# Cross maxima of two heads at once, in the two 64-row halves of the array

## The chip, the core and the metric

One core of a Trainium2 chip runs the whole program. Its engines are TensorE (PE, with PEld for its weight loads), VectorE (DVE), ScalarE (ACT), GpSimd (POOL) and SyncE (SP, which here only issues DMAs). The metric is the device time of one execution in microseconds. The kernel before takes 4889.64 us (median of three runs, 4889.48 to 4889.67).

## The reference

The input is 16 sequences of 512 tokens with 256 channels, and for each a context of 1601 rows with 128 channels. Per sequence the reference computes

- a layer norm of x, then attention with 16 heads of 16 channels: causal attention of the 512 queries on the 512 own keys, and, with other projections, attention of 512 queries on the 1601 context keys; the two outputs are added, projected, scaled by tanh of a gate and added to x;
- a second layer norm, a shared SwiGLU block, and a mixture of 32 experts, of which each token takes the best 4 with a capacity per expert; again gated and added.

Both softmaxes are taken in full: exp of the scaled scores divided by its sum. A softmax may subtract any number from a row of scores first. The kernel subtracts a bound on the row's maximum, and the change is in how that bound is found.

## The kernel before, in words

**Stages.** One program per engine, synchronised by counting semaphores. A prologue P prepares sequence 0; then a part F, fourteen parts M and a part L, one for each of the 16 sequences; then X, the experts and a merge. A part goes through 68 slots of two steps each (136 steps): 2 halves of the 16 heads (`ch`), in each 2 groups of four heads (`v`), in each 13 context tiles and 4 own tiles of up to 128 keys. The group number is g = 2 ch + v.

**One step.** `scores` (lines 456 to 468) multiplies the keys of a tile with the queries of two heads into two of three PSUM banks; ACT takes the exponential (L662); after the second step `weighted` (L489) multiplies four heads' probabilities with their values, 32 output columns of the array for each head, in float32. Between them stand the items that the planner has put into this step.

**Stacks.** Queries and keys are split into three bfloat16 pieces (high, middle, low). `qst[g]` and `kst[g]` hold, for four heads side by side, six blocks of 16 rows: block r holds piece `QP[r]` of the queries and piece `KP[r]` of the keys, so that one product over 96 rows gives six products of pieces. Two more rows (96 and 97) hold the shift that is subtracted; the keys have ones there. SP fills a stack with six DMAs for each of three kinds of piece (`q`, `ck0`, `ck3`; L1233), each for 16 rows of all four heads.

**Maxima.** The shift of group g+1 is found while group g is worked on. Items `own` (L561, L562) and `cross` (L545) each multiply 128 queries with up to 512 keys over 96 rows into one bank of a ring of four; `rest` (L552) does the last 66 context keys for four query tiles of one head. For a group there are 16 `own`, 48 `cross` and 4 `rest`. DVE reduces each bank to its row maximum (L849): the own ones into `mc`, the others into `pmx`. `whole` (L854) reduces `pmx` further, `shift` (L567) transposes the result, ACT and DVE split it in two bfloat16 rows `mr`, and SP writes these into the query stack (L1310). The first scores of the next group wait for this write.

**Order.** `plan` deals the items with fixed places first, then `fill` spreads a group's maxima over 34 steps by costs. In a step, the items of `DEFERRED` (projections, values, `shift`) come last. Each item that needs a bank takes the next of the ring (`Plan`); PE waits for the earlier reader of that bank (`take`, L450), and DVE or ACT for the item's product. PE, DVE, ACT and SP each go through the steps in order, and what an engine waits for holds all that stands behind it on this engine. Part of DVE's work for a deferred item (`second`) is done in the following step.

Of the kernel before, what the change touches and what calls it, by code (L numbers as in the profile page):

```python
# [100 lines left out]
RB, SB = 4, 3  # L101
# [50 lines left out]
def plan(kind):  # L152
# [54 lines left out]
    return [sorted(here, key=lambda it: it[0] in DEFERRED) for here in out]  # L207
# [3 lines left out]
BANKS = {"trans": 1, "split": 1, "value": 1, "own": 1, "cross": 1, "rest": 1, "shift": 1, "outproj": 1, "router": 1,  # L211
# [5 lines left out]
class Plan:  # L217


    def __init__(self, kind):  # L220
        self.kind, self.items = kind, plan(kind)
        self.bank, self.turn, self.number, self.uses = {}, {}, {}, [0] * RB
        n = 0
        for here in self.items:
            for it in here:
                for i in range(BANKS.get(it[0], 0)):
                    self.bank[it, i], self.turn[it, i], self.number[it, i] = n % RB, self.uses[n % RB] + 1, n + 1
                    self.uses[n % RB] += 1
                    n += 1
        self.entries = n  # L230
# [5 lines left out]
def build_attention(nc, B, x, ctx_t, w, scr, stacks, wall, table):  # L236
    tokens, cap, stride, groups, dump = limits(B)
    QP, KP = (0, 0, 1, 1, 0, 2), (0, 1, 0, 1, 2, 0)
    KR = D * len(QP)
# [3 lines left out]
    with ExitStack() as ctx:  # L243
# [85 lines left out]
        tab, tmp = (s.rearrange("p (k c) -> p k c", c=NC2) for s in (tab, tmp))  # L329
        gates_of = lambda part: (act_x, sig_x) if part.kind == "X" else (act_t, sig_t)  # L330
# [18 lines left out]
        freed = [event(f"freed{k}", **{kind: p.uses[k] for kind, p in PLANS.items()}) for k in range(RB)]  # L349
# [19 lines left out]
        setup = event("setup", P=4)  # L369

        oned = event("oned", 16, P=8)
        tabled = event("tabled", X=29)
# [23 lines left out]
        stacked = [event(f"stacked{g}", 12 * 16, **loads[g]) for g in range(4)]  # L396
        stacked_rest = [event(f"stacked_rest{g}", 6 * 16, **loads[g]) for g in range(4)]
# [18 lines left out]
        def read(eng, part, it, i=0, **how):  # L416

            p = PLANS[part.kind]
            eng.wait_ge(freed[p.bank[it, i]], part, p.turn[it, i], **how)
# [4 lines left out]
        def free_of(part, it, i=0):  # L424
            return freed[bank_of(part, it, i)].sem
# [21 lines left out]
        def pe_program(eng):  # L447
            pe = Engine(eng, spare["pe"])

            def take(part, it, i=0):  # L450

                k, turn = PLANS[part.kind].bank[it, i], PLANS[part.kind].turn[it, i]
                pe.wait_ge(freed[k], part, turn - 1)
                return pm[:, k, :]
# [15 lines left out]
            def weighted(part, n):  # L470
# [10 lines left out]
                if n == 0:  # L481
                    for k in range(RB):
                        pe.wait_ge(freed[k], part, 0)
# [10 lines left out]
            def item(part, it):  # L494
# [46 lines left out]
                elif what == "cross":  # L541
                    g, j, qt, of = it[1:]
                    dst = take(part, it)
                    pe.wait_ge(stacked_rest[g], part, load_no(part, g))
                    eng.matmul(dst, qst[g][0:KR, j, 128 * qt:128 * qt + 128],  # L545
                               kst[g][0:KR, j, T + 512 * of:T + 512 * of + 512], start=True, stop=True).then_inc(ring.sem, 1)
                elif what == "rest":
                    g, j = it[1:]
                    dst = take(part, it)
                    pe.wait_ge(stacked_rest[g], part, load_no(part, g))  # L550
                    for qt in range(NQ):
                        mm = eng.matmul(dst[:, 66 * qt:66 * qt + 66], qst[g][0:KR, j, 128 * qt:128 * qt + 128],  # L552
                                        kst[g][0:KR, j, T + TC - 66:T + TC], start=True, stop=True)
                        if qt == NQ - 1:
                            mm.then_inc(ring.sem, 1)
                elif what == "own":
# [3 lines left out]
                    pe.wait_ge(stacked[g], part, load_no(part, g))  # L560
                    eng.matmul(dst[:, 0:n], qst[g][0:KR, j, T + 128 * qt:T + n], kst[g][0:KR, j, 0:n], start=True, stop=False)  # L561
# [78 lines left out]
            pe.wait_ge(setup, start, 4)  # L640
# [11 lines left out]
        def act_program(eng):  # L652
# [92 lines left out]
            act.wait_ge(setup, start, 4)  # L745
            run(start)
            run(Part("F", 0, B - 2))
# [8 lines left out]
        def dve_program(eng):  # L756
# [72 lines left out]
            def item(part, it):  # L829
# [9 lines left out]
                elif what in ("cross", "rest", "own"):  # L839
                    g, j = it[1:3]  # L840
                    full(dve, part, it)
                    src = pm[:, bank_of(part, it), :]
                    if what == "cross":
                        dst = pmx[:, j, it[3], it[4]:it[4] + 1]
                    elif what == "rest":
                        dst, src = pmx[:, j, :, 3], src[:, 0:66 * NQ].rearrange("p (q n) -> p q n", q=NQ)
                    else:
                        dst, src = mc[g % 2][:, 8 * j + 4 + it[3]:8 * j + 5 + it[3]], src[:, 0:128 * (it[3] + 1)]
                    eng.tensor_reduce(dst, src, AX.X, ALU.max).then_inc(free_of(part, it), 1)  # L849
                elif what == "whole":  # L850
                    g = it[1]
                    for last in max_items(g)[0][-RB:]:
# [157 lines left out]
            start = Part("P", 0, B - 2)  # L1010
            item(start, ("stats1",))
# [7 lines left out]
            dve.wait_ge(setup, start, 4)  # L1019
# [9 lines left out]
        def pool_program(eng):  # L1029
# [154 lines left out]
            pool.wait_ge(setup, start, 4)  # L1184
# [19 lines left out]
        def sp_program(eng):  # L1204
            sp = Engine(eng, spare["sp"], alone=True)

            def item(part, it):
# [14 lines left out]
                elif what == "stack":  # L1222
# [8 lines left out]
                    sp.wait_ge(wrote[i], part, 0 if ch else 2 if kind == "ck3" else 1)  # L1231
                    for r, src in enumerate(parts):
# [469 lines left out]
```

## Time and profile before

| | |
|---|---|
| median of three runs | 4889.64 us |
| profiled execution | 4880.23 us, its span 4878.4 us |
| PE busy | 4346.8 us, 89% |
| DVE busy | 3531.7 us, 72% |
| ACT busy | 2695.4 us, 55% |
| POOL busy | 1646.7 us, 34% |
| granted TensorE clock, mean | 0.961 of full speed |

The 40 slices of the span, each digit a tenth of the slice (9 is 90% or more):

```profile
PE   5999999999999999999999999999999995588882
DVE  5788777787878787878787877878877773244443
ACT  1665656565655566565656565656565653344441
PEclk7999999999999999999999999999999998799996
```

The attention of the 16 sequences fills the slices from the second to the thirty-third. PE's busy time contains the ends of its pipelined products, which are modelled, so that a busy PE isn't one at its peak. An M part lasts about 250 us; the part that the rows below are taken from begins at 2099.90 us and ends at 2350.26 us.

### The profile page before, as it was taken

What the parts mean: (1) busy time and instruction counts of PE and PEld (TensorE: products, weight loads), DVE (VectorE), ACT (ScalarE), POOL (GpSimd) and SP (SyncE); (2) the same over time, 40 slices, a digit from 0 to 9 for tenths busy, and PEclk for the clock granted to TensorE, in tenths of its full rate; (3) what the DMA queues carried; (4) which work ended last, traced back from release to release, by engine and by line L of the source; (5) the groups of instructions that cost most, each with busy time, mean ns of one, the idle gap of its engine ahead of it and who ended that gap; (6) DMA issues with size and microseconds to landing.
All of it is one profiled execution on the core that took longest, in us unless ns stands there. A gap on an engine that the chain in (4) does not pass through costs nothing. (4 is left out here: it accounts for less than half of the span.)

```text
span 4878.4 us, 75159 instructions
## 1 busy us (share of the span) xinstructions
PE 4346.8 (89%) x25317; PEld 1903.2 (39%) x25317; DVE 3531.7 (72%) x7733; ACT 2695.4 (55%) x5523; POOL 1646.7 (34%) x2163
## 2 busy tenths in 40 slices
PE   5999999999999999999999999999999995588882
PEld 2333333334333433333333333333333332477771
DVE  5788777787878787878787877878877773244443
ACT  1665656565655566565656565656565653344441
POOL 1122323232323232323232222323232314388883
PEclk7999999999999999999999999999999998799996
DMA  5353545454534344544444434444444443888888
GB/s 118 68 92 71 108 82 106 78 111 81 102 79 101 76 104 81 109 83 108 83 104 86 99 83 102 84 100 88 98 93 98 94 96 118 181 150 150 150 151 243
DMA packets 363501, 513.24 MB, mean 105 GB/s; under 512 B 64124, under 2 KB 227820, under 8 KB 363176
## 3 DMA queue, kind: packets, MB, share of 16 engines
q1 hardware_dynamic: 272592, 385.16, 37.5%
q0 software_dynamic: 87728, 115.39, 13.3%
q10 hardware_dynamic: 2856, 8.52, 0.4%
q8 instruction: 183, 3.00, 0.3%
q14 instruction: 142, 1.16, 0.1%
HBM read 288.49 MB, written 201.27 MB: 100 GB/s over the span
## 5 line engine op out<-in xcount | busy, mean ns | idle before, releaser
L662 ACT ACTIVATE prob<-scores 128x512 f32<-128x512 f32 (+3 forms) x4352 | 2151.0, 561 | 1321.9 <-PE scores L467 1290.6
L849 DVE TENSOR_REDUCE pmx<-ring 128x1 f32<-128x512 f32 (+1 forms) x3328 | 1997.7, 660 | 187.4 <-PE ring L545 176.7
L467 PE MATMUL scores<-stacks 98*128 98x512 bf16 (+3 forms) x4352 | 1270.7, 369 | 66.6 <-ACT prob L662 37.6
L489 PE MATMUL outs<-prob,vt 128*32 128x512 f32 x8704 | 1096.7, 576 | 13.7 <-POOL prob L1051 12.7
L545 PE MATMUL ring<-stacks 96*128 96x512 bf16 x3072 | 985.8, 390 | 86.1 <-DVE pmx L849 77.2
L467 PEld LDWEIGHTS scores<-stacks 98*128 98x128 bf16 (+1 forms) x4352 | 338.2, 99 | 1242.3 <-ACT prob L662 716.2
L849 DVE TENSOR_REDUCE mc<-ring 128x1 f32<-128x128 f32 (+3 forms) x1024 | 438.7, 480 | 148.6 <-PE ring L562 115.6
L1573 POOL DMA_INDIRECT scratch_sums<-e_yo,e_tok x320 | 495.9, 1550 | 118.8 <-issue 87.8
L1051 POOL TENSOR_SCALAR_AFFINE_SELECT prob<-prob 128x512 f32<-128x512 f32 x256 | 167.9, 656 | 1074.7 <-ACT prob L662 1072.2
L545 PEld LDWEIGHTS ring<-stacks 96*128 96x128 bf16 x3072 | 303.0, 99 | 508.1 <-DVE pmx L849 244.0
L1121 POOL TENSOR_TENSOR split<-rest,split 128x512 bf16<-128x512 f32 (+1 forms) x224 | 218.5, 975 | 817.7 <-DVE split L943 817.2
L1545 DVE TENSOR_SCALAR e_yo<-e_py,e_wcol 128x256 f32<-128x256 f32 x320 | 140.1, 479 | 286.5 <-DMA scratch_sums<-e_yo,e_tok 283.3
L940 DVE SCALAR_TENSOR_TENSOR rest<-ring,bcol,split 128x512 f32<-128x512 f32 (+1 forms) x224 | 153.0, 683 | 249.4 <-ACT split L696 247.4
L561 PE MATMUL ring<-stacks 96*128 96x128 bf16 (+3 forms) x1024 | 273.9, 310 | 56.6 <-DVE mc L849 20.9
L489 PEld LDWEIGHTS outs<-prob,vt 128*32 128x32 f32 x8704 | 172.5, 109 | 356.3 <-issue 313.1
L1447 PE MATMUL e_ph<-e_xt,e_we 128*128 128x256 f32 x1280 | 307.1, 383 | 3.9 <-ACT e_xt L1483 3.5
L1110 POOL DMA_INDIRECT scratch_slots<-split,rows x256 | 252.6, 987 | 92.4 <-issue 69.7
L1492 ACT COPY e_we<-stacks 128x768 f32 x160 | 133.1, 832 | 246.5 <-issue 142.2
L1447 PEld LDWEIGHTS e_ph<-e_xt,e_we 128*128 128x128 f32 x1280 | 241.0, 191 | 45.7 <-ACT e_xt L1483 8.6
L1456 PE MATMUL e_py<-e_we,e_act 128*128 128x256 f32 x640 | 178.8, 402 | 61.9 <-DVE e_act L1529 55.3
L696 ACT ACTIVATE split<-ring,bcol 128x512 bf16<-128x512 f32 (+1 forms) x224 | 142.2, 637 | 137.4 <-PE ring L516 108.1
L562 PE MATMUL ring<-maskb,identb 128*128 128x128 bf16 x1024 | 212.9, 224 | 0.0
(165 smaller groups left out, 3747.4 us busy)
## 6 DMA issues: line engine op xcount, KB each, us to landing
stacks<-scratch_parts SPq DMA_DIRECT2D x768, 128.0 KB, 7.0
stacks<-scratch_parts SPq DMA_DIRECT2D x384, 136.1 KB, 10.1
scratch_parts<-split SPq DMA_DIRECT2D x64, 768.0 KB, 4.4
e_xin<-scratch_slots SPq DMA_DIRECT2D x160, 289.0 KB
scratch_parts<-split SPq DMA_DIRECT2D x32, 816.8 KB, 4.4
num<-oc POOLq DMA_DIRECT2D x256, 64.0 KB
den<-scratch_inverses POOLq DMA_DIRECT2D x63, 256.0 KB, 8.7
ct<-in_ctx_t_dram SPq DMA_DIRECT2D x16, 800.5 KB, 8.1
```

The costliest lines, as they stand in the source:

```text
L467: eng.matmul(ps[0:m, k, q0:T], kst[g][0:KR + 2, j, k0:k0 + m], qst[g][0:KR + 2, j, qc + q0:qc + T], start=True, stop=True).then_inc(scored ...
L489: mm = eng.matmul(po[32 * j:32 * j + 32, q0:T], vt[ch][0:m, VW * vi + VE * hl:VW * vi + VE * hl + 32], prob[0:m, n % 2, j, q0:T], start=kt ...
L545: eng.matmul(dst, qst[g][0:KR, j, 128 * qt:128 * qt + 128], kst[g][0:KR, j, T + 512 * of:T + 512 * of + 512], start=True, stop=True).then_ ...
L561: eng.matmul(dst[:, 0:n], qst[g][0:KR, j, T + 128 * qt:T + n], kst[g][0:KR, j, 0:n], start=True, stop=False)
L562: eng.matmul(dst[:, 128 * qt:n], identb[:, :], maskb[:, :], start=False, stop=True).then_inc(ring.sem, 1)
L662: eng.activation(prob[0:m, n % 2, j, q0:T], ps[0:m, i % SB, q0:T], ACT.Exp, scale=SCALE).then_inc(exped.sem, 1)
L849: eng.tensor_reduce(dst, src, AX.X, ALU.max).then_inc(free_of(part, it), 1)
L1110: eng.indirect_dma_start(scr["slots"], bass.IndirectOffsetOnAxis(ap=rows[:, NQ * k + q:NQ * k + q + 1].bitcast(U32), axis=0), xs[:, ROW * ...
L1121: eng.tensor_tensor(last, rest[:, no % 2, 0:n], mid, ALU.subtract).then_inc(low.sem, 1)
L1447: op = eng.matmul(phd[i][:, m, :], we[g % UW][:, c0:c0 + H], xt[i][:, kc, :], start=kc == 0, stop=kc == KC - 1)
L1456: op = eng.matmul(py[i][:, q, :], act[i][:, 128 * q:128 * q + 128], we[g % UW][:, 2 * KC * H:], start=True, stop=True)
L1573: eng.indirect_dma_start(scr[f"sums{i}"], bass.IndirectOffsetOnAxis(ap=tok[u][:, q:q + 1].bitcast(U32), axis=0), yo[g % UO][:, q, :], None ...
```

## The change

A `cross` or `rest` item now stands for two heads, 2 jp and 2 jp + 1. Each head's product is over 48 rows (three products of pieces, high with high, high with middle, middle with high) in place of 96, the even head on rows 0 to 47 and the odd head on rows 64 to 111. The two products go to two neighbouring banks of the ring, and one DVE operation reduces both banks to two columns of `pmx`.

For this the stacks get another order of rows: a head's first three blocks lie in its own half, the other three in the rest of the rows, and 16 rows of zeros fill the gap, so that a full product is over 112 rows (`KR`) and the shift lies in rows 112 and 113. A stack is filled with twelve DMAs for each kind in place of six, each for 16 rows of two heads. The zeros are written once, by 16 DMAs from SP in the prologue, from an area that DVE clears. A pair takes two banks that begin at an even one, so that a bank may be left out; a pair's two banks are freed together, by semaphores of their own. In a step the pairs stand behind the other items and ahead of the deferred ones, and the planner's costs are those of pairs.

```
 def max_items(g):
     out = [("own", g, j, qt) for j in range(4) for qt in range(NQ)]
-    for j in range(4):
-        out += [("cross", g, j, qt, part) for qt in range(NQ) for part in range(3)] + [("rest", g, j)]
-        costs += [0.82] * (3 * NQ) + [0.46]
+    for jp in range(2):
+        out += [("cross", g, jp, qt, part) for qt in range(NQ) for part in range(3)] + [("rest", g, jp)]
+        costs += [1.45] * (3 * NQ) + [0.85]
...
-    return [sorted(here, key=lambda it: it[0] in DEFERRED) for here in out]
+    return [sorted(here, key=lambda it: 2 if it[0] in DEFERRED else int(it[0] in PAIRS)) for here in out]
+PAIRS = ("cross", "rest")
...
+                two = it[0] in PAIRS
+                n += n % 2 if two else 0
...
-    KR = D * len(QP)
+    KR, K3 = 112, 3 * D
+    row_of = lambda r, odd: D * r + 64 * odd if r < 3 else D * (r - 3) + (0 if odd else K3)
...
                 elif what == "cross":
-                    g, j, qt, of = it[1:]
-                    dst = take(part, it)
+                    g, jp, qt, of = it[1:]
+                    dst = [take(part, it, i) for i in range(2)]
                     pe.wait_ge(stacked_rest[g], part, load_no(part, g))
-                    eng.matmul(dst, qst[g][0:KR, j, 128 * qt:128 * qt + 128],
-                               kst[g][0:KR, j, T + 512 * of:T + 512 * of + 512], start=True, stop=True).then_inc(ring.sem, 1)
+                    for i in range(2):
+                        r = 64 * i
+                        eng.matmul(dst[i], qst[g][r:r + K3, 2 * jp + i, 128 * qt:128 * qt + 128],
+                                   kst[g][r:r + K3, 2 * jp + i, T + 512 * of:T + 512 * of + 512], start=True, stop=True
+                                   ).then_inc(ring.sem, 1)
...
+                    full(dve, part, it, 1)
+                    k = bank_of(part, it)
                     if what == "cross":
-                        dst = pmx[:, j, it[3], it[4]:it[4] + 1]
+                        dst, src = pmx[:, 2 * jp:2 * jp + 2, it[3], it[4]], pm[:, k:k + 2, :]
...
                     for r, src in enumerate(parts):
-                        eng.dma_start(dst[g][D * r:D * r + D, :, c0:c0 + cn],
-                                      scr["parts"][ch, PIECES.index(kind), src][64 * v:64 * v + 64, 0:cn].rearrange(
-                                          "(h d) c -> d h c", d=D)).then_inc(done[g].sem, 16)
+                        by_head = pieces[src][64 * v:64 * v + 64, 0:cn].rearrange("(h o d) c -> o d h c", d=D, o=2)
+                        for odd in range(2):
+                            at = row_of(r, odd)
+                            eng.dma_start(dst[g][at:at + D, odd:4:2, c0:c0 + cn], by_head[odd]).then_inc(done[g].sem, 16)
...
+            for g in range(4):
+                for stack, n in ((qst[g], 2 * T), (kst[g], T + TC + 1)):
+                    for odd, at in ((0, 2 * K3), (1, K3)):
+                        eng.dma_start(stack[at:at + D, odd:4:2, :], zeros[:, 0:2 * n].rearrange("p (h c) -> p h c", h=2)
+                                      ).then_inc(empty.sem, 16)
```

## Rows read from the trace of the kernel before

**Rows 1.** One M part: stretch, length, PE, PEld, DVE, ACT, POOL busy, clock, DMA share, GB/s.

```profile
2099.90:2350.26 250.36, 236.89 (x1423) 91.38 (x1424) 201.09 (x430) 150.35 (x305) 71.85 (x114) 0.98 0.47 93
2099.90:2121.45 21.55, 21.52 (x156) 11.14 (x157) 15.98 (x43) 13.17 (x25) 3.95 (x7) 1.00 0.55 108
2121.45:2146.76 25.31, 25.07 (x154) 8.05 (x151) 24.61 (x43) 16.95 (x32) 7.03 (x7) 1.00 0.61 80
2146.76:2170.52 23.76, 21.99 (x146) 10.00 (x142) 20.75 (x51) 12.14 (x28) 7.79 (x24) 0.93 0.15 36
2170.52:2230.84 60.32, 58.55 (x325) 24.21 (x322) 40.89 (x85) 33.01 (x67) 9.53 (x24) 1.00 0.45 90
2230.84:2251.22 20.38, 19.58 (x111) 5.97 (x107) 17.48 (x34) 13.67 (x26) 8.14 (x12) 1.00 0.34 99
2251.22:2274.03 22.81, 17.17 (x88) 4.21 (x85) 22.13 (x52) 11.76 (x23) 3.59 (x2) 0.85 0.89 160
2274.03:2315.40 41.37, 38.86 (x278) 16.44 (x275) 34.24 (x83) 24.49 (x51) 22.43 (x27) 1.00 0.34 86
2315.40:2350.26 34.86, 34.15 (x195) 11.35 (x192) 25.02 (x46) 25.16 (x53) 9.39 (x11) 1.00 0.52 99
```

**Rows 2.** What PE waited for in that part: us, times, longest.

```profile
PE scores L467 <- DMA stacks<-mr: 0.6, 1, 0.6
```

**Rows 3.** Cross products alone (L545), same windows: PE and PEld busy, count in brackets.

```profile
2099.90:2121.45 21.55, 3.14 (x10) 0.97 (x10) 1.00 0.55 108
2121.45:2146.76 25.31, 11.37 (x38) 3.69 (x38) 1.00 0.61 80
...
2170.52:2230.84 60.32, 11.42 (x36) 3.60 (x36) 1.00 0.45 90
...
2251.22:2274.03 22.81, 6.31 (x16) 1.73 (x16) 0.85 0.89 160
...
2315.40:2350.26 34.86, 7.68 (x25) 2.44 (x25) 1.00 0.52 99
```

**Rows 4.** PE's timeline near the part's end: start us, length us, instruction.

```profile
2312.23 0.60 PE L545 MATMUL ring<-stacks 96*128 96x512 bf16 x2
2312.67 0.59 PE L467 MATMUL scores<-stacks 98*128 98x512 bf16 x2
...
2314.08 0.39 PE L545 MATMUL ring<-stacks 96*128 96x512 bf16 x1 [0.39 <-DVE pmx L849]
2314.40 1.06 PE L489 MATMUL outs<-prob,vt 128*32 128x512 f32 x8
```

**Rows 5.** Groups of the page: busy us, mean ns of one, idle before and its releaser.

```profile
L489 PE MATMUL outs<-prob,vt 128*32 128x512 f32 x8704 | 1096.7, 576 | 13.7 <-POOL prob L1051 12.7
L545 PEld LDWEIGHTS ring<-stacks 96*128 96x128 bf16 x3072 | 303.0, 99 | 508.1 <-DVE pmx L849 244.0
```

**Rows 6.** DVE's reductions by shape, whole span, columns as in rows 5.

```profile
L849 DVE TENSOR_REDUCE pmx<-ring 128x1 f32<-128x512 f32 x3072 | 1920.4, 680 | 184.4 <-PE ring L545 175.4 <-issue 0.4 <-remote 0.2
L849 DVE TENSOR_REDUCE mc<-ring 128x1 f32<-128x128 f32 x256 | 71.5, 279 | 55.6 <-PE ring L562 55.1 <-issue 0.4
```

**Rows 7.** DVE's timeline in the second stretch of rows 1.

```profile
2120.47 23.37 DVE L849 TENSOR_REDUCE pmx<-ring 128x1 f32<-128x512 f32 x39
```

**Rows 8.** What DVE waited for in that part: us, times, longest.

```profile
DVE pmx L849 <- PE ring L545: 11.1, 15, 1.3
```

**Rows 9.** SP's DMA issues at the part's end, timeline.

```profile
2339.27 3.53 SPq L1233 DMA_DIRECT2D stacks<-scratch_parts  x6
2347.48 1.14 SPq L1310 DMA_DIRECT2D stacks<-mr  x2
```

**Rows 10.** SP's last load in the prologue and its next issue, timeline.

```profile
13.51 0.43 SPq L1349 DMA_DIRECT2D gates<-in_g_ffn_dram  x1
...
35.02 9.17 SPq L1301 DMA_DIRECT2D scratch_parts<-split  x3
```

**Rows 11.** PE's first product of maxima in the prologue, timeline.

```profile
60.90 0.27 PE L561 MATMUL ring<-stacks 96*128 96x128 bf16 x1 [14.57 <-DMA stacks<-scratch_parts]
```

More of the change, by code:

```diff
@@ L205, in plan @@
         deal(at, (0, 1), [("whole", q % 4), ("shift", q % 4)], 0.3)
-    return [sorted(here, key=lambda it: it[0] in DEFERRED) for here in out]
-BANKS = {"trans": 1, "split": 1, "value": 1, "own": 1, "cross": 1, "rest": 1, "shift": 1, "outproj": 1, "router": 1,
+    return [sorted(here, key=lambda it: 2 if it[0] in DEFERRED else int(it[0] in PAIRS)) for here in out]
+PAIRS = ("cross", "rest")
+BANKS = {"trans": 1, "split": 1, "value": 1, "own": 1, "cross": 2, "rest": 2, "shift": 1, "outproj": 1, "router": 1,
          "hidden": 2, "shared": 1, "rank": 1, "spread": 2, "table": 1}
@@ L329, in build_attention @@
         tab, tmp = (s.rearrange("p (k c) -> p k c", c=NC2) for s in (tab, tmp))
+        nothing = late[0:D, 0:T + TC + 1]
         gates_of = lambda part: (act_x, sig_x) if part.kind == "X" else (act_t, sig_t)
@@ L347, in build_attention @@
         ring = event("ring", **{k: p.entries for k, p in PLANS.items()})
-        freed = [event(f"freed{k}", **{kind: p.uses[k] for kind, p in PLANS.items()}) for k in range(RB)]
+        freed = [event(f"freed{k}", **{kind: p.ones[k] for kind, p in PLANS.items()}) for k in range(RB)]
+        freed2 = [event(f"freed_two{k}", **{kind: p.twos[k] for kind, p in PLANS.items()}) for k in range(RB // 2)]
         exped = event("exped", **each(4 * SLOTS))
@@ L416, in read @@
         def read(eng, part, it, i=0, **how):
-            p = PLANS[part.kind]
-            eng.wait_ge(freed[p.bank[it, i]], part, p.turn[it, i], **how)
+            kind, k, turn = PLANS[part.kind].free[it, i]
+            eng.wait_ge((freed2 if kind == "two" else freed)[k], part, turn, **how)
         def bank_of(part, it, i=0):
@@ L424, in free_of @@
         def free_of(part, it, i=0):
-            return freed[bank_of(part, it, i)].sem
+            kind, k, _ = PLANS[part.kind].free[it, i]
+            return (freed2 if kind == "two" else freed)[k].sem
         def split_of(ch, kind):
@@ L450, in take @@
             def take(part, it, i=0):
-                k, turn = PLANS[part.kind].bank[it, i], PLANS[part.kind].turn[it, i]
-                pe.wait_ge(freed[k], part, turn - 1)
-                return pm[:, k, :]
+                for kind, k, turn in PLANS[part.kind].before[it, i]:
+                    pe.wait_ge((freed2 if kind == "two" else freed)[k], part, turn)
+                return pm[:, bank_of(part, it, i), :]
             def scores(part, n, pair):
@@ L481, in weighted @@
                 if n == 0:
-                    for k in range(RB):
-                        pe.wait_ge(freed[k], part, 0)
+                    for ev in freed + freed2:
+                        pe.wait_ge(ev, part, 0)
                 if n == SLOTS // 2:
@@ L560, in item @@
                     pe.wait_ge(stacked[g], part, load_no(part, g))
+                    if part.kind == "P":
+                        pe.wait_ge(empty, part, 16)
                     eng.matmul(dst[:, 0:n], qst[g][0:KR, j, T + 128 * qt:T + n], kst[g][0:KR, j, 0:n], start=True, stop=False)
@@ L851, in item @@
                     g = it[1]
-                    for last in max_items(g)[0][-RB:]:
+                    items = max_items(g)[0]
+                    for last in [it for it in items if it[0] == "own"][-RB:] + items[-RB // 2:]:
                         read(dve, part, last)
@@ L1349, in sp_program @@
             eng.dma_start(gates[:, 1:2], w["g_ffn"].partition_broadcast(128)).then_inc(loaded.sem, 16)
+            sp.wait_ge(setup, start, 1)
+            zeros = nothing.bitcast(BF16)
+            for g in range(4):
[3 more added lines that the diff above has]
+                                      ).then_inc(empty.sem, 16)
             sp.wait_ge(loaded, start, LOADS)
```

66 lines of the change are left out of this document (41 added, 25 removed).

## The prediction

> **What bounds the kernel now.** I read the page first: PE is busy for 89% of the span and DVE for 72%, and the last slices belong to the experts, which the change doesn't touch. Then I cut one M part into eight stretches, at slots where the planned work changes kind, and compared the busy times. The reader is to see that there is no single bound [rows 1]. In the first, fourth and eighth stretch PE is busy for 97 to 100% of the time and DVE for 68 to 74%: PE sets the pace. In the second and sixth DVE is busy for 97%; in the sixth PE is at 75%. The third, fifth and seventh are mixed (PE 93 to 96%, DVE 83 to 87%). In the second stretch both engines are full: 39 reductions run in 23.37 us without a gap [rows 7], 0.60 us each. The cross products are spread over all of these: of 192 in a part (3072 in 16 parts, rows 6), 10 + 36 + 25 = 71 lie where PE is the limit, 38 + 16 = 54 where DVE is, and the other 67 in the mixed stretches [rows 3]. So a gain on PE and a gain on DVE have to be priced apart.
>
> **The change, part by part.**
>
> *Products.* Back to back, two products of 512 columns take 0.44 us from their start to the start of the next (2312.67 less 2312.23), 0.22 each [rows 4]; their length of 0.39 overlaps the next one. A pair costs 0.44 today. That two row halves run at once is not in this trace. The nearest row is the weighted product: four heads in four column tiles, two passes each, stand as 8 instructions within 1.06 us though one lasts 0.58 on average [rows 4, 5], so tiles of the array do overlap. I take 0.22 for a pair; the other end is 0.44, one half after the other.
>
> *Switching.* A half-array product stands between full ones. The trace has such a change of shape: the last cross product ahead of the weighted ones holds PE for 0.32 us (2314.40 less 2314.08), not 0.22 [rows 4], so a change costs 0.10. From the items as they will be dealt I count, in an M part, 83 steps that hold a pair or more. Each needs a change in and one out, but in 39 of them the weighted product follows at once and would have needed its change anyway: 127 more changes. That is 12.7 us a part or 0.13 us on each of the 96 pairs. Ends: nothing, if the change hides, and 0.20, if one weight load of 0.099 us [rows 5] that is hidden now shows too.
>
> So PE gains 0.22 - 0.13 = 0.09 us for each pair, with ends of 0.22 (free changes), -0.04 (dear changes) and -0.13 (no overlap). The full products over 112 or 114 rows in place of 96 or 98 cost nothing: they stream the same columns. The eight `rest` pairs of 66 columns are left out, as an eighth of a cross product's columns is at stake in each of their products.
>
> *Reductions.* By shape, 128 columns take 0.279 us and 512 take 0.680 [rows 6]: 0.134 for each 128. A pair of 1024 columns should last 0.680 + 4 × 0.134 = 1.22, and back to back, where a single shows 0.60 in place of 0.68, 1.14. Two singles take 1.20. DVE gains 0.06 us for each pair. Ends: 1.07 by the slope alone (gain 0.13), and 2 × 0.68 = 1.36 if a second bank costs a start of its own (loss 0.16). I take the middle, which is the row's own line carried on.
>
> *Sum of a part.* PE's stretches: 35.5 pairs × 0.09 = 3.2 us. DVE's: 27 × 0.06 = 1.6. Mixed: 33.5 at the smaller price, 0.06, 2.0. Together 6.8 us.
>
> *What is late next.* The ring held four products, 4 × 0.60 = 2.4 us of DVE's work; now it holds two pairs, 2.28 us, but a bank is freed only with its neighbour and an odd bank ahead of a pair is left out. DVE waits for a cross product 15 times in a part already, 11.1 us or 0.74 each [rows 8]. I charge two more such waits, 1.5 us; ends are none, and a good share of the 60 pairs outside PE's stretches (a rival below). Behind a waiting pair on PE stand the step's deferred items and the weighted product, and ACT waits for the next scores.
>
> *SP's queue.* Six issues take 3.53 us, 0.59 each [rows 9], and twelve will take 7.1. At a part's end the six for the next group's last piece start at 2339.27, and the write of the shift follows at 2347.48, so twelve end at 2346.4 and the shift's issue keeps its place by 1 us. But PE already waits 0.6 us in a part for that write to land [rows 2], and it will share the rings with transfers that end later. I charge 0.5 us; ends 0 and 3.5 (the added issue time, if the shift has to wait for all of it). SP's other issues behind stacks, the load of the context among them, are late by 3.5 us too; I cost these at nothing, since they are dealt several steps ahead of their readers.
>
> 6.8 - 1.5 - 0.5 = 4.8 us a part. F and the 14 M have 192 cross products and L, with three groups, 144: 15.75 parts, 75.6 us.
>
> *Prologue.* Its first maxima wait for the stacks, 14.57 us [rows 11]. Twelve more issues ahead of them are 7.1 us if issuing limits, and nothing if the unchanged bytes do; I take 4. Its 24 pairs return 24 × 0.06 = 1.4. The 16 writes of zeros, 9.4 us at 0.59, fall between SP's last load at 13.51 and its next issue at 35.02 [rows 10] and cost nothing; with less than 12 us of room left they would begin to show. Net +2.6.
>
> In all -73 us: 4880.2 - 73 = 4807 for an execution like the profiled one. That one is 9.4 us shorter than the median of the runs, 4889.6, from which I get 4817.
>
> **Rivals.**
>
> *The evacuation is the bound.* With PE relieved, DVE sets the pace in all stretches. For it: in the second stretch both are full already. Against it: 68 to 74% in the first, fourth and eighth. Then all 96 pairs count at 0.06: 5.8 - 2.0 = 3.8 us a part, 60 less 2.6, hence 4832. The Trainium skill, "TensorEngine Tiling (Array Packing)", section PSUM Bottleneck, states this as the rule: tiling speeds up the array, not the reading of its results, which may then be the limit. The trace bears it out in two of the eight stretches.
>
> *The changes of shape are free.* PE's stretches gain 35.5 × 0.22 = 7.8, the others 3.6 as above: 11.4 - 2.0 = 9.4 a part, -148 + 3, hence 4744. For it: a half's weights are small. Against it: the 0.10 that the trace shows for such a change.
>
> *The ring runs dry (slower).* PE leaves the ring for the weighted product, 1.06 us, and two scores, 0.44, with a change of shape on both sides: 1.6 us and more, longer than one pair's 1.14. Where a `split` or `value` holds a bank of the other two, only one pair can be ready, and DVE idles. Price 0.74 a wait [rows 8]. It decides from 6.3 / 0.74 = 8 or 9 waits in a part, one in seven of the 60 pairs outside PE's stretches. With one in four (15 waits) the part is 11.1 - 6.3 = 4.8 us longer: +76 + 3, hence 4968. Against it: 2.28 us of work in the ring is nearly what it was, and rows 7 show it to be enough.
>
> *The changes are dear.* At 0.20 PE loses 0.04 on 69 pairs, 2.8, against 1.6 gained in DVE's stretches; with 2.0 of charges +3.2 a part, hence 4943.
>
> *The halves don't overlap.* The change then isn't what it says: 69 × 0.13 = 9.0 lost, 1.6 gained, 2.0 charged: +9.4 a part, hence 5040. Against it: the four column tiles.
>
> **How the numbers follow.** Forecast 0.42, evacuation 0.14, free changes 0.15, gains and losses that cancel to within 10 us 0.06, dry ring 0.12, dear changes 0.05, no overlap 0.06. A measurement of this kernel can tell 0.2%, some 10 us, from no change. Faster: 0.71; same: 0.06; slower: 0.23. The predicted time is the forecast's, 4817. Its own range, with half or one and a half times the gain, is 4780 to 4855. The range reaches down to the free changes, 4740, and up to 4925, which takes in a ring that runs dry in about one pair of five; outside remain the dry ring's and the dear changes' upper parts, no overlap, and a little below.
>
> **What would show it.** Products: two half products start within some hundredths of a microsecond of each other, and a pair holds PE for 0.22, not 0.44. Changes: a pair ahead of a full product holds it for 0.32. Reductions: 1.22 long, 1.14 apart. Ring: DVE's waits for cross products stay near 11 us a part; twice that proves the ring right. SP: PE's wait for the shift stays below 1.5 us a part. Gains: the first, fourth and eighth stretch shorten by 2 to 4% and the second by 4 to 5%. The prediction is wrong if pairs don't overlap, if a change costs 0.2, or if DVE's idle time grows by more than 6 us a part.

## The result, and the profile after

The changed kernel is slower: 4940.8 us (median; 4931.3 to 4949.9) against 4887.4 for the kernel before in the same rounds, a ratio of 1.0112 with a 95% interval of 1.0098 to 1.0125. The forecast was 4817, its range 4740 to 4925; the result lies outside it and on the other side of no change.

The busy times of the whole span, from the page after:

```profile
PE 4215.8 (85%) x25317; PEld 1738.3 (35%) x25317; DVE 3434.0 (70%) x6070; ACT 2694.4 (55%) x5523; POOL 1647.3 (33%) x2163
```

PE was at 89% and DVE at 72%; both are lower. Four stretches of the M part that answers to [rows 1], and the part, with the same slots in each stretch (from:to, length, busy time of PE, PEld, DVE, ACT and POOL, clock, DMA share, GB/s):

```profile
2122.02:2376.76 254.74, 227.57 (x1426) 80.31 (x1423) 194.35 (x326) 150.08 (x305) 72.41 (x115) 0.99 0.36 93
2122.02:2143.23 21.21, 20.61 (x158) 10.52 (x155) 14.63 (x38) 13.29 (x25) 5.47 (x9) 1.00 0.58 124
2143.23:2169.57 26.34, 23.92 (x156) 5.89 (x153) 25.02 (x23) 16.64 (x32) 5.86 (x7) 1.00 0.29 67
...
2192.53:2255.09 62.56, 58.65 (x327) 21.70 (x323) 39.77 (x65) 33.12 (x67) 9.63 (x25) 0.97 0.32 86
...
2338.54:2376.76 38.22, 34.43 (x199) 10.22 (x196) 24.82 (x32) 25.07 (x53) 9.58 (x11) 1.00 0.38 97
```

Both engines do less: in this part PE is busy for 227.6 us (it was 236.9) and DVE for 194.4 (201.1), so what the change was to save, it saved. The part is still 4.4 us longer, and not by a lower clock, which is 0.99 here and was 0.98. PE was busy for 97 to 100% of the first, fourth and eighth stretch, and is now at 97, 94 and 90%; the last two got longer, 62.6 for 60.3 and 38.2 for 34.9. The second stretch, full on both before, took 25.3 us and takes 26.3.

The mean of the 14 M parts, from a part's first scores product to the next part's (worked out from the trace, as everywhere below), is 255.6 us against 251.1. That is 62 us; F and L give back 10, and prologue and tail cost 5.

### The profile page after: what moved, and what is told of

It reads as the page before. It is cut to its first block and busy times, and to the rows that moved or that the text cites. A ratio compares the mean times of both kernels' runs of the same rounds, so it can differ in the third digit from the quotient of the medians.

```text
span 4935.4 us, 74733 instructions
## 1 busy us (share of the span) xinstructions
PE 4215.8 (85%) x25317; PEld 1738.3 (35%) x25317; DVE 3434.0 (70%) x6070; ACT 2694.4 (55%) x5523; POOL 1647.3 (33%) x2163
## 3 DMA queue, kind: packets, MB, share of 16 engines
q14 instruction: 138, 1.13, 0.1%
## 5 line engine op out<-in xcount | busy, mean ns | idle before, releaser
L885 DVE TENSOR_REDUCE pmx<-ring 128x2 f32<-128x1024 f32 (+1 forms) x1664 | 1894.6, 1178 | 261.8 <-PE ring L571 238.2
L491 PE MATMUL scores<-stacks 114*128 114x512 bf16 (+3 forms) x4352 | 1274.6, 372 | 40.8 <-ACT prob L693 30.5
L571 PE MATMUL ring<-stacks 48*128 48x512 bf16 x3072 | 596.6, 394 | 236.9 <-DVE pmx L885 207.6
L491 PEld LDWEIGHTS scores<-stacks 114*128 114x128 bf16 (+1 forms) x4352 | 319.3, 98 | 1224.2 <-issue 674.6
L571 PEld LDWEIGHTS ring<-stacks 48*128 48x128 bf16 x3072 | 144.2, 93 | 767.1 <-DVE pmx L885 386.9
L592 PE MATMUL ring<-stacks 112*128 112x128 bf16 (+3 forms) x1024 | 266.5, 308 | 59.8 <-DVE mc L874 34.3
L1494 PEld LDWEIGHTS e_ph<-e_xt,e_we 128*128 128x128 f32 x1280 | 241.1, 191 | 46.1 <-ACT e_xt L1530 10.2
```

The lines of the kernel that those rows point to most:

```text
L491: eng.matmul(ps[0:m, k, q0:T], kst[g][0:KR + 2, j, k0:k0 + m], qst[g][0:KR + 2, j, qc + q0:qc + T], start=True, stop=True).then_inc(scored ...
L571: eng.matmul(dst[i], qst[g][r:r + K3, 2 * jp + i, 128 * qt:128 * qt + 128], kst[g][r:r + K3, 2 * jp + i, T + 512 * of:T + 512 * of + 512], ...
L1494: op = eng.matmul(phd[i][:, m, :], we[g % UW][:, c0:c0 + H], xt[i][:, kc, :], start=kc == 0, stop=kc == KC - 1)
```

## Where it went: one slot read closely

A slot is four scores products, the crosses dealt to it in two half slots, and a weighted product. Before, 5 items of `cross` or `rest` are the usual load of a full slot (18 of the 68 slots of a part; 4 more have 6). Pairs come whole: after, 16 slots have three pairs, in 11 of them all crosses, and 21 have two. TensorE's timeline of one full slot before (start us, length us, instruction):

```profile
2118.40 0.60 PE L467 MATMUL scores<-stacks 98*128 98x512 bf16 x2
2118.84 0.60 PE L545 MATMUL ring<-stacks 96*128 96x512 bf16 x2
2119.28 0.60 PE L467 MATMUL scores<-stacks 98*128 98x512 bf16 x2
2119.71 0.81 PE L545 MATMUL ring<-stacks 96*128 96x512 bf16 x3
2120.45 1.07 PE L489 MATMUL outs<-prob,vt 128*32 128x512 f32 x8
2121.45 0.60 PE L467 MATMUL scores<-stacks 98*128 98x512 bf16 x2
```

and of a slot with three pairs after, with VectorE's reductions:

```profile
2143.23 0.60 PE L491 MATMUL scores<-stacks 114*128 114x512 bf16 x2
2143.77 0.39 PE L571 MATMUL ring<-stacks 48*128 48x512 bf16 x2
2144.09 0.61 PE L491 MATMUL scores<-stacks 114*128 114x512 bf16 x2
2144.63 0.39 PE L571 MATMUL ring<-stacks 48*128 48x512 bf16 x2
2145.51 0.39 PE L571 MATMUL ring<-stacks 48*128 48x512 bf16 x2 [0.49 <-DVE pmx L885]
2145.83 1.06 PE L513 MATMUL outs<-prob,vt 128*32 128x512 f32 x8
2146.83 0.60 PE L491 MATMUL scores<-stacks 114*128 114x512 bf16 x2
...
2142.90 4.81 DVE L885 TENSOR_REDUCE pmx<-ring 128x2 f32<-128x1024 f32 x4
```

The slot before goes through in 3.05 us without a gap, the one after takes 3.60. The ring has four banks, two pairs. The third pair takes the banks of the first, and waits for its reduction. From the first pair's start to the third's are 1.74 us (2145.51 less 2143.77): the products, a joint reduction of 1.22 and the freeing. From the third pair to the next slot's first pair are 0.32 for itself, 1.00 for the weighted product and 0.54 for two scores with their change of shape, 1.86. Together 3.60, a loop that closes once a slot. VectorE is not far behind this loop: three reductions at 1.13 are 3.39, and its pause in such a slot is only 0.11 us. Slots of two pairs and nothing else take 2.72 us, which is TensorE's own work in them. Ten crosses in two slots took 2 × 3.0 us; as 6 + 4 they take 3.60 + 2.72 = 6.32. A slot of six single crosses took nearly as long before, 3.52, but only 2 slots of a part held six; now 11 do.

Over the mean part, the 11 slots with three pairs of crosses got 4.6 us longer together; they hold 66 crosses where 53 stood. The other 57 slots, with 13 crosses fewer, gave back only 0.1; the time that they spent at the lower of TensorE's two clock levels rose by 3.7 us, of which more below.

In the one M part, what PE waited for before, and then what DVE and PE waited for after (us, times, longest):

```profile
PE ring L545 <- DVE pmx L849: 5.7, 9, 3.7
```

```profile
DVE pmx L885 <- PE ring L571: 15.2, 18, 2.0
PE ring L571 <- DVE pmx L885: 13.6, 21, 1.2
```

DVE's waits, which the prediction watched, rose only from 11.1 [rows 8] to 15.2. The shortness of the ring showed on the other side: PE waited 21 times for a bank instead of 9, and the weighted product, the next scores and ACT stood behind it.

## The experiments

The code lines below are shortened, and some stand for several of the kernel. Ratios are against the kernel before in the rounds of the same job. "Part" is the mean M part of the profiled run (before 251.1, after 255.6), "low clock" the time in its sixteen parts F to L at the lower of TensorE's two clock levels, 1.2 instead of 2.4 GHz (before 143 us, after 174).

### The change taken apart

**Pairs reduced and freed apart.** Halves and dealing by pairs stay.

```
-  full(dve, part, it, 1); tensor_reduce(pmx[two heads], pm[:, k:k + 2, :]) -> frees both
+  for i in 0, 1: full(dve, part, it, i); tensor_reduce(pmx[one head], pm[:, bank i, :]) -> frees bank i
```

> The change with one part undone: the pairs stay on PE, but each bank is reduced by a DVE operation of its own and freed by itself, each half product waits for its own bank, and no bank is left out. Theory (the joint ring: two banks freed together leave PE too little room, PE waits with the weighted product behind it, and DVE then runs dry): the ring is again four deep, DVE is back at 0.60 us a product, and PE keeps its gain of about 3 us a part: 4835 to 4875 us. Rival A (the dealing: pairs come as whole pieces, three in a slot, and that unevenness costs the time): the plan is that of the change, so 4940 us or more. Rival B (the stacks' new order and the doubled DMAs): about 4940. Rival C (the changes of shape of the array cost more than 0.10): about 4940.

Ratio 1.0085 [1.0071, 1.0099], 4934 us, part 255.0. The theory that joint freeing alone makes the loss fell. (The low clock rose to 242 us, so the two differ in more than the freeing.) The same kind of slot, and its reductions on VectorE:

```profile
2145.99 0.70 PE L570 MATMUL ring<-stacks 48*128 48x512 bf16 x3
2146.90 0.39 PE L570 MATMUL ring<-stacks 48*128 48x512 bf16 x1 [0.21 <-DVE pmx L884]
...
2144.34 4.30 DVE L884 TENSOR_REDUCE pmx<-ring 128x1 f32<-128x512 f32 x7
```

The wait is shorter, but now seven reductions run in 4.30 us without a gap: six crosses fill VectorE for 3.62 us. A slot of three pairs costs 3.6 either way.

**Weighted product ahead of the second half slot's items.**

```
+  if pair: weighted(part, n - 1)     # ahead of the items of the second half slot, no more behind them
```

> The change, with the weighted product of a slot moved ahead of the items of its second step, so that a pair that waits for its banks no longer holds it. Theory (joint ring): the slots of three pairs go from 3.60 to about 3.40 us, and waits of PE for DVE have the weighted product out of the way: 4 to 6 us a part less, 4850 to 4885 us. Rivals A, B and C: no mechanism of theirs is touched, 4930 to 4950.

Ratio 1.0280 [1.0267, 1.0294]: a clear miss. The dense slots were a little shorter, but the items behind the weighted product came later, and DVE's wait for ACT's split rose from 323 us to 383. The low clock rose too, from 174 us to 304; how the two share the loss is not shown. The order of PE's queue has more than the ring to serve.

**Joint pairs on full rows.** Each product again over 112 rows, one behind the other.

```
-  qst[g][r:r + 48, ...], kst[g][r:r + 48, ...]      # r = 0 or 64
+  qst[g][0:112, ...], kst[g][0:112, ...]
```

> The change with the two products of a pair over all 112 rows, one after the other, in place of two row halves at once (pairs of banks, joint reduction and joint freeing stay). Theory (joint ring): PE loses what the halves gave, some 9 us of work a part, of which the stretches where PE sets the pace show 3 to 5: 4980 to 5020 us. Rival C (changes of shape): these go away, so 4920 us or less. Rivals A and B: between 4940 and 4990.

Ratio 1.0259 [1.0243, 1.0276], 5017 us, as expected. Given the joint pairs, the halves are worth 1.5%, 72 us. The loop of the slot says why:

```profile
2197.04 0.60 PE L491 MATMUL scores<-stacks 114*128 114x512 bf16 x2
2197.48 0.60 PE L571 MATMUL ring<-stacks 112*128 112x512 bf16 x2
2197.92 0.59 PE L491 MATMUL scores<-stacks 114*128 114x512 bf16 x2
2198.35 0.59 PE L571 MATMUL ring<-stacks 112*128 112x512 bf16 x2
2199.40 0.60 PE L571 MATMUL ring<-stacks 112*128 112x512 bf16 x2 [0.45 <-DVE pmx L885]
2199.93 1.06 PE L513 MATMUL outs<-prob,vt 128*32 128x512 f32 x8
2200.93 0.39 PE L491 MATMUL scores<-stacks 114*128 114x512 bf16 x1
```

Both legs of the loop are longer, as a pair's products come one after the other: 1.92 from the first pair to the third instead of 1.74 (2199.40 less 2197.48), and 1.97 from there to the next slot's first pair instead of 1.86. The slot takes 3.89 (2200.93 less 2197.04).

**The new stack order alone.** The kernel before with the twelve loads, the zeros and the full products over 112 rows.

> The kernel before with only the stacks' new order: products over 112 and 114 rows, twelve DMAs in place of six, the rows of zeros; maxima by single heads as before. Theory (joint ring): the prologue is 3 us longer, a part at most 0.5: 4888 to 4900 us. Rival B (stacks and DMAs): 4925 us or more, most of the loss. Rivals A and C: as the theory.

Ratio 0.9953 [0.9940, 0.9966], part 251.2. The layout is not the cause; at 4873 us it came out below even the theory's 4888. It is the only version that leaves no work out and beat the kernel before, by some 22 us. Where these come from is not settled, as its profiled run is only some 3 us shorter than the one of before: F and L are 15 us shorter there, prologue and tail 11 longer.

**Dealing by pairs alone**: the layout, full rows, single reductions; only the planner's step is two crosses.

```
-  out += [("cross", g, j, qt, part) ...]; costs 0.82, 0.46
+  out += [("cross", g, jp, qt, part) ...]; costs 1.45, 0.85      # two crosses, each bank reduced and freed by itself
```

> The kernel before in its products (each over the full 112 rows, one after the other) and in its reductions (one bank at a time, each bank freed as soon as it is read), with the new order of the stacks, and with the crosses dealt to the slots two at a time at the new costs (1.45 and 0.85 for a pair instead of 2 x 0.82 and 2 x 0.46). The theory, that the loss of the change lies in the dealing by pairs: the halves were worth 77 us (5017 against 4941) and the freeing of the two banks together about nothing (4934 against 4941), so this should cost about what the run with full rows did: 4990 to 5025 us. The rival, that the dealing costs nothing and the two banks read together are what starves the ring: 4870 to 4900 us, as the run with the new stack order alone (4873).

Ratio 1.0052 [1.0034, 1.0070], 4922 us, part 253.5. Between the two expectations: dealing by pairs costs 48 us against the layout alone (25 above before, where that was 23 below), 2.3 us a part. The 11 slots that now hold three pairs of crosses got 4.3 us longer (slots 5 and 6, with 5 and 4 crosses before, went from 3.05 and 2.97 to 3.52 and 3.58), and the other 57, with 13 crosses fewer, gave back 2.0. The rest of what joint pairs on full rows lost, 100 us, is the joint reduction with its late second product.

**The planner's costs**, three ways: dealing alone at twice the old costs; the kernel before at half the new ones; the changed kernel at twice the old ones.

> As the kernel with the dealing alone, but with the costs of a pair set to twice those of a single cross (1.64 and 0.92), so that the planner fills a slot as it did before and only the step, two crosses instead of one, is coarser. If it is the coarse step: within 15 us of the dealing alone, so 4980 to 5030. If it is the lower costs, by which more is put into a slot than it holds: back to 4870 to 4910.

> The kernel before, crosses one at a time on full rows, with the planner's costs of one cross lowered to half of those of the changed kernel's pair (0.725 and 0.425 instead of 0.82 and 0.46). If the lower costs make the loss: 4950 to 5000 us. If the coarse step makes it: 4870 to 4900, no change to speak of.

> The changed kernel with a pair's costs set back to twice those of a single cross (1.64 and 0.92 instead of 1.45 and 0.85). If the coarse step makes the loss: 4925 to 4955 us, as the changed kernel (4941). If the lower costs make it, the halves come through: 4800 to 4860.

Ratios 1.0078 [1.0060, 1.0095], 1.0032 [1.0017, 1.0047] and 1.0131 [1.0112, 1.0151]. The old costs didn't cure the dealing or the change, and the new ones alone made 16 us, between the two expectations: it is mainly the coarse step, not its price.

### Halves without pairs

**Heads in turn on full rows** (control), and the same **on halves, singly**: dealt, reduced and freed one at a time.

```
   out += [("cross", g, 2 * jp + i, qt, part) for qt ... for part ... for i in range(2)]      # both
+  r = 64 * (j % 2); qst[g][r:r + 48, j, ...], kst[g][r:r + 48, j, ...]                        # halves
```

> The kernel with the new stack order and crosses dealt one at a time at the old costs, each over the full 112 rows, with one thing more: the two heads of a pair come in turn (head 0, head 1, head 0, ...) instead of all of one head first. A control for the next run. No theory gives it a price: as the run with the new stack order alone, 4865 to 4885 us with the kernel before at 4895.

> As the control, but each cross on 48 rows of its own half, so that neighbours of different heads can overlap on TensorE, while they are dealt, reduced and freed one at a time. The theory that the loss is in the dealing by pairs: without it the halves do no harm, 4865 to 4890 where VectorE, with two reductions of 0.60 us a pair, is the one that fills the dense slots, and down to 4810 if TensorE's saved 0.09 us a pair comes through. The rival, that the halves on TensorE cost by themselves (the run with pairs freed apart stood 16 us worse with halves than with full rows): 4890 to 4930.

Control 0.9995 [0.9986, 1.0004], 4895 us; halves 1.0132 [1.0117, 1.0148], 4962 us. The control missed its 4865 to 4885: the heads' turn alone costs some 20 us against the layout, for a reason that these runs don't show. The rival was right and more than right: without any dealing by pairs the halves cost 67 us against the control. In a full slot they gain next to nothing:

```profile
2153.60 0.60 PE L471 MATMUL scores<-stacks 114*128 114x512 bf16 x2
2154.13 0.39 PE L550 MATMUL ring<-stacks 48*128 48x512 bf16 x2
2154.46 0.61 PE L471 MATMUL scores<-stacks 114*128 114x512 bf16 x2
2155.00 0.70 PE L550 MATMUL ring<-stacks 48*128 48x512 bf16 x3
2155.62 1.06 PE L493 MATMUL outs<-prob,vt 128*32 128x512 f32 x8
2156.62 0.39 PE L471 MATMUL scores<-stacks 114*128 114x512 bf16 x1
...
2153.34 3.71 DVE L858 TENSOR_REDUCE pmx<-ring 128x1 f32<-128x512 f32 x6
```

3.02 us against 3.05 in the control: VectorE, at 0.60 a cross, sets the slot as soon as TensorE doesn't. The loss lies elsewhere. The part is 4.5 us longer, and the low clock rose from 96 us to 239 over the run, 10.5 us a part. Over the 14 parts of halves singly, a part's length goes with its time at the low clock at 0.33 us for each, so some 3.5 of the 4.5 us (an estimate from that slope) are the clock. A second estimate gives more: if each of the 68 slots is taken at its median over the parts in which it was free of the lower clock, the part sums to 251.4 us with halves and 251.0 without.

**Joint reduction where two heads happen to stand together**, 42 of 104 pairs.

> As the kernel with halves singly, but where the two heads of a pair come one behind the other in a half slot and lie in two neighbouring banks (42 of 104 pairs of a middle part), one VectorE operation reduces both and frees both. If VectorE's work decides in the dense slots: 42 x 0.06 us a part, some 40 us less than halves singly. If the joint freeing decides (two banks held until the long reduction has ended, which made 100 us on full rows and 13 on halves where all crosses come in pairs): 5 to 40 us more.

Ratio 1.0169 [1.0155, 1.0184], 4978 us, 16 us more than without, at about the same low clock (232 us): the joint freeing costs, by itself, more than its shorter reduction gives.

**Both heads on the lower half**, so that nothing overlaps. Three of the six products are left out, for the odd heads the other three.

> The kernel with halves singly, but with every cross on the lower 48 rows of the array, both heads (three of the six products of each, for the odd heads the other three): nothing overlaps any more, while the number of rows and the changes of shape stay. TensorE's own need rises above that of full rows by the changes alone. Halves singly stood 67 us above its control on full rows, with 239 us at the lower clock in the profiled run against 96. If the low clock comes from products on few rows, its time stays near 240 us and the run at 4950 to 5000. If it comes from the overlap, which leaves TensorE idle sooner: about 100 us at the lower clock and, with the changes of shape (0.10 us, some 130 a part, only in part beside other work), 4900 to 4960.

Ratio 1.0383 [1.0357, 1.0409], 5080 us, above both expectations; low clock 379 us. In the full slot TensorE alone now needs 3.36 us instead of the control's 3.05, three changes of shape at 0.10. The low clock rose further with no overlap, so it doesn't take the overlap to bring it; beyond that the run mixes two things and doesn't separate them.

### What saved work is worth

**Products over 256 of 512 columns**, on the layout alone (half of each cross's columns keep what the bank held). **Reductions over 384 of 512 columns**, on the same base and on the changed kernel (a quarter is left out of the maxima).

```
 e14  eng.matmul(dst[:, 0:256], ..., kst[g][0:112, j, T + 512 * of:T + 512 * of + 256])
 e15  src = src[:, 0:384]
 e16  src = pm[:, k:k + 2, 0:384]
```

> The new stack order with crosses dealt singly on full rows (4873 against 4895), and each cross product over 256 of its 512 columns (the other half of the maxima is read from what the bank held before): 0.11 us less on TensorE for each of 192 crosses a part, twice what the halves were to save, without halves and without changes of shape. By the prediction's way of counting, with 71 of 192 crosses in stretches that TensorE limits and a further part in mixed ones: 8 to 15 us a part, 4640 to 4745. If what TensorE saves is not worth time here (VectorE or the chain decides, and the clock is lower where TensorE does less): 4840 to 4890, and more than 150 us at the lower clock.

> The same base, products whole, and each reduction over 384 of the 512 columns (a quarter of the columns left out of the maxima): about 0.13 us less on VectorE for each of 192 crosses, 25 us a part. By the prediction's count (121 of 192 crosses in stretches that VectorE limits at least in part): 8 to 16 us a part, 4620 to 4745. If neither engine's own work decides but the chain of single items: above 4800.

> The changed kernel with each joint reduction over 2 x 384 instead of 2 x 512 columns (a quarter left out): 0.27 us less on VectorE for each of 96 pairs a part. If slots with three pairs are bound by VectorE (3.60 us) and those with two by TensorE (2.72), the first fall to about 3.1 to 3.3 and the second stay: 8 to 14 us a part, 4720 to 4815. If the slots of three pairs wait for the pair of banks whatever the reduction takes: above 4880.

*Products:* 0.9842 [0.9821, 0.9863], 4810 us, part 247.8, between the two expectations. TensorE's products fall by 192 × 0.107 = 20.5 us a part, the part by 3.4: a sixth. Low clock 222 us against 99, so part of what was saved went to the clock: 8.3 us more at the lower level a part, at the slope of these 14 parts, 0.33, some 2.7 us (an estimate). One stretch (slots 40 to 48 of one part), on the layout alone and with short products:

```profile
2246.01:2282.71 36.70, 29.84 (x188) 9.98 (x184) 35.14 (x88) 20.62 (x41) 5.92 (x5) 0.95 0.43 105
```

```profile
2207.21:2245.83 38.62, 30.57 (x187) 11.27 (x184) 35.48 (x88) 20.38 (x41) 5.95 (x5) 0.87 0.47 101
```

With less work for TensorE the stretch got longer by 1.9 us: mean clock 0.87 instead of 0.95. Over the 14 parts these slots took 36.5 and 38.8 us.

*Reductions:* on the layout 0.9737 [0.9720, 0.9753], 4758 us, part 243.2, 8.0 us for 25 us of work on VectorE: a third, at the lower edge of its forecast. On the changed kernel 0.9732 [0.9714, 0.9749], 4754 us, part 243.4, 12.2 us for 25: nearly half, within its forecast. The low clock fell in both, to 48 us from 99 and to 85 from 174, so the clock has its part in these gains. The slot of three pairs:

```profile
2049.08 0.60 PE L491 MATMUL scores<-stacks 114*128 114x512 bf16 x2
2049.62 0.39 PE L571 MATMUL ring<-stacks 48*128 48x512 bf16 x2
...
2051.09 0.39 PE L571 MATMUL ring<-stacks 48*128 48x512 bf16 x2 [0.22 <-DVE pmx L885]
2051.41 1.06 PE L513 MATMUL outs<-prob,vt 128*32 128x512 f32 x8
2052.41 0.39 PE L491 MATMUL scores<-stacks 114*128 114x512 bf16 x1
```

3.33 us: 0.27 less than 3.60, where three reductions shortened by 0.27 each would have given 0.81 if VectorE's work set the slot. Exactly one reduction lies on the loop, and it is the one that the third pair waits for (1.47 from first to third pair instead of 1.74). The slots of two pairs stayed at 2.72.

## Why the prediction was wrong, step by step

**Right in kind and size.** *Products*: the half products of a pair start 3 ns apart (median), and a pair holds TensorE for 0.32 with its change of shape (2144.09 less 2143.77): 0.22 and 0.10 as taken from [rows 4]. *Reductions*, answering to [rows 6]:

```profile
L885 DVE TENSOR_REDUCE pmx<-ring 128x2 f32<-128x1024 f32 x1536 | 1815.5, 1218 | 257.0 <-PE ring L571 238.2 <-issue 3.5
```

1.218 long, as forecast, and 1.13 to 1.14 apart back to back. *SP's queue*: twelve issues at a part's end take 6.24 us and the shift's write goes out behind them at 2373.05, but PE's waits for it are 1.6 us in the whole run (9.6 before); the 0.5 a part was not needed. *Prologue*: +2.9 for +2.6.

```profile
2364.38 6.24 SPq L1275 DMA_DIRECT2D stacks<-scratch_parts  x12
2373.05 1.14 SPq L1350 DMA_DIRECT2D stacks<-mr  x2
```

**Failed: "Sum of a part".** It turned each saved microsecond of the engine that a stretch is put down to into time, 6.8 us a part. The runs with shortened work price this: TensorE's savings are worth a sixth, VectorE's a third, what the clock took or gave included. 96 × 0.09 / 6 + 96 × 0.06 / 3 = 3.4 us (an estimate from those two runs). A busy share of 97% over a stretch of 60 us hides slots that the two engines fill by turns, and the full ones are full on both: relieve one and the other holds the slot, at 0.60 a cross.

**Failed: "What is late next", mis-sized.** Two more waits of 0.74, 1.5 us a part, stood for the ring. Instead every slot of three pairs waits for its own first pair, as the ring holds two, and takes 3.60 us where it holds nothing else; PE's waits for crosses' banks went from 5.7 us to 13.6 in one part. The prediction's own sign did come: DVE's idle time in the part grew by 11.1 us (49.3 before, 60.4 after), where more than 6 was to show it wrong. And the dealing, of which I counted the steps to price the changes of shape, was not looked at as a load by slot: 6 and 4 where 5 had been the usual load, and 11 slots of six crosses where there were 2 (3.52 us each). Dealing alone is +2.3 us a part (253.5 less 251.2).

**Missing: the lower clock.** No term stood for it. In the changed kernel the same five slots (24 to 28) of two M parts, each with its first slot:

```profile
425.78:448.43 22.65, 20.66 (x118) 7.58 (x115) 15.84 (x28) 12.21 (x23) 3.16 (x16) 1.00 0.31 86
425.78:431.20 5.42, 4.04 (x32) 1.50 (x29) 4.82 (x13) 2.08 (x4) 2.69 (x14) 1.00 0.01 2
937.54:961.80 24.26, 22.26 (x118) 8.14 (x114) 15.84 (x28) 12.20 (x23) 3.16 (x16) 0.93 0.27 81
937.54:944.58 7.04, 5.66 (x33) 2.06 (x29) 4.82 (x13) 2.08 (x4) 3.16 (x16) 0.76 0.01 2
```

DVE's and ACT's work is the same to 0.01 us; one spell at 1.2 GHz makes the five slots 1.61 us longer, all of it in the first. Eight of the 14 M parts show 22.65 or 22.66 there and six 24.2 to 24.3. Low clock rose by 3.7 us a part from before to after; at the slope over the changed kernel's 14 parts, 0.38, that is 1.4 us of the 4.4 (an estimate). Slots free of it, taken as for the halves singly, sum to 250.6 us against 248.5, which leaves up to 2.3 for the clock. It is a term of the mean: the part shown in the result had less of the lower clock than before (6.8 us for 10.2) and was 4.4 us longer all the same.

**The part put together**, along the kernels: layout +0.1, dealing by pairs +2.3, halves +1.4 (its low clock, 8.5 us more at 0.31, takes 2.6 and more than eats a gain of about 1.2, both estimates), joint reduction and freeing +0.6 (its shorter reduction against its longer hold): 4.4. Other orders of the same steps give other shares: on full rows the joint reduction costs 6.7 and the halves then return 4.7. The split is of this path; the sum is measured.

**The rivals.** *The ring runs dry* named the right resource and was off in place: PE waits, not DVE, and not one pair in four but one in each slot of three pairs. *Evacuation is the bound* was right about the dense slots, but as a forecast (faster, 4832) it failed. The Trainium skill, "TensorEngine Tiling (Array Packing)", gives two rules here. PSUM Bottleneck was cited; halves singly bear it out: their full slot takes 3.02 us, five reductions at 0.60, against 3.05. The other, Gotcha 1: PSUM Pressure, says that row tiles write to different PSUM banks and so raise the pressure on them. This case agrees in that a pair takes two of the four banks and the third pair waits, in a slot of 3.60; but freed apart the pairs take 3.62, so this pressure only keeps the saving of the joint reductions (3 × 1.13 = 3.39) from showing, and is not what made the slot dear. *Changes are dear* came nearest in number, 4943, by a mechanism that the 0.10 refutes.

**Open**: what brings the lower clock. Its time rose in all three comparisons of halves with full rows (96 to 239 us singly, 119 to 242 with pairs freed apart, 79 to 174 with joint pairs), with short products on full rows (99 to 222) and without overlap (379), but also in the kernel before with lower planner costs and whole products (143 to 198); and it fell from 119 to 79 when pairs on full rows were joined. No one cause that fits all of these is shown.

## What to carry to other kernels

Before a saving is priced by an engine's busy share, take one slot out of the timeline and ask which loop closes it: a step that both engines fill pays little for the relief of one, and a coarser unit of work in a ring of the same depth makes a new loop through its own first entry. Price the depth of the buffer in the new unit (four banks were four crosses and became two pairs), and look at the planned load slot by slot, not as a sum over a part. Shorten the work on one engine in a throwaway run to learn what a microsecond there is worth; here it was a sixth on TensorE and a third on VectorE, with the clock's answer in it.

## What the runs showed of the hardware

- Work taken off TensorE came back in part as clock: half as many columns in the cross products took the mean clock of slots 40 to 48 in one part from 0.95 to 0.87, and the stretch from 36.7 to 38.6 us. The Trainium skill, "TensorE: Matmul & The Clock Gate", section A second HAM failure mode: psum-queue depth-cycling, tells of a kernel that cycles through PSUM banks and swings between the two levels as TensorE pauses between its groups. The traces here don't bear these pauses out as the cause: from the control to halves singly TensorE's waits for a reduction ahead of its crosses fell from 77.1 to 65.9 us while the time at the lower level rose from 96 to 239, and from dealing alone to joint pairs on full rows they rose from 69.4 to 177.7 while it fell from 119 to 79.
- A change between products over all rows of the array (114 here) and over one half (48) costs 0.10 us each way, also where nothing overlaps: three of them took a slot from 3.05 to 3.36.
